# A selective-scan stage with another order of its jobs, one ScalarE function set, and a later gating

## The chip, the cores and the metric

One core of a Trainium2 chip runs the whole program in one launch. The metric is the device time of the launch in microseconds, the median of several runs; lower is better.

## The reference, cut to what matters

Six sublayers run on 2048 tokens of 256 features; the second of them is the selective scan that the change touches:

```python
proj = jnp.einsum('blh,oh->bol', x, W_in)
h, gate = jnp.split(proj, 2, axis=1)                 # 512 rows each
h = silu(causal_conv(h, conv_w) + conv_b)            # 4 taps, depthwise: u
ssm_p = jnp.einsum('bil,oi->blo', h, Wx)
ts, Bm, Cm = jnp.split(ssm_p, [128, 144], axis=-1)   # 128, 16, 16
ts, Bm, Cm = rms(ts), rms(Bm), rms(Cm)
delta = softplus(jnp.einsum('blr,ir->bil', ts, Wdt) + dt_bias)
# for every time t, with 16 states n for each of 512 rows i:
#   s = exp(delta * A) * s + delta * B * u ;  y = sum_n s * C
y = (y + D * u) * silu(gate)
return jnp.einsum('bil,hi->blh', y, Wout)
```

## The kernel before

The class Scan works on 4 chunks of 512 tokens; each chunk has 32 units, one for every state n (16) of each half of the 512 rows. In a unit ScalarE writes the decays exp(delta A) to PSUM (two instructions), GpSimd makes delta u B, VectorE runs the scan over 128x1024 elements and then weights the states with C, which TensorE has broadcast to a bank (`spread`), and TensorE adds the weighted states to banks 4 and 5 by a product with the identity. Beside that, after each unit's product TensorE does at most one job of the table JOBS through bank 7, in this order of units: an entry (name, ahead) is a product of this chunk (0), the next (1) or the one before (-1). The jobs are h (input product), v (convolution), g (gate product), xp (product with Wx), ms (mean of squares), dt (product with Wdt), out (output product), ln and rt (transposing and routing for the next stage). ScalarE takes a job's result one unit later, ahead of which it has issued the decays two units on. Softplus is relu(x) + log(1 + exp(-|x|)), for half of the rows at a time, with a correction for what 1 + e loses, on ScalarE and GpSimd. Every FIFO below is in program order, and bank 7 is handed from job to job.

Of the kernel before, what the change touches and what calls it, by code (L numbers as in the profile page):

```python
# [27 lines left out]
NCH = TOK // CHUNK  # L28
# [846 lines left out]
class Scan:  # L875
# [9 lines left out]
    N = NCH * UNITS  # L885
    NBUF = 4
    RING = 4
    BANK = 7
    NORM = (RANK, 2 * NST)
    JOBS = {0: ("dt2", 0), 1: ("out0", -1), 2: ("dt3", 0), 3: ("h0", 1), 4: ("out1", -1), 5: ("h1", 1),  # L890
# [4 lines left out]
    FIRST = ("h0", "h1", "v0", "v1", "h2", "h3", "v2", "v3", "xp0", "xp1", "ms0", "ms1", "g0", "dt0", "dt1", "g1")  # L895

    def __init__(self, k, tag, ins, before, tail, table):
# [122 lines left out]
    def pool(self, e):  # L1020
        e.wait_ge(self.s_load.sem, 16 * self.LOADS)
        e.memset(self.mean[0][:], 1.0 / RANK).then_inc(self.s_one.sem, 1)
        e.memset(self.eps[:], EPS).then_inc(self.s_one.sem, 1)
        e.memset(self.hp[:, :, :, 0:KCONV - 1], 0.0).then_inc(self.s_one.sem, 1)
        for m in range(IB):
            for tap in range(KCONV):
                e.tensor_scalar(self.taps[:, m, tap, :], self.k.ident[:], self.cw[:, m, tap:tap + 1], None,
                                ALU.mult).then_inc(self.s_diag.sem, 1)
        for m in range(IB):
            e.tensor_scalar(self.Dd[:, m, :], self.k.ident[:], self.D[:, m:m + 1], None,  # L1030
                            ALU.mult).then_inc(self.s_diag.sem, 1)

        def inputs(q):
            c, h, n = self.unit(q)
            if n == 0:
                e.wait_ge(self.s_dtu.sem, self.s_dtu.at(2 * c + h + 1))
            e.wait_ge(self.s_B[q % self.RING].sem, self.s_B[q % self.RING].at(16 * (q // self.RING + 1)))
            if q >= self.NBUF:
                e.wait_ge(self.s_y.sem, self.s_y.at(q - self.NBUF + 1))
            e.tensor_tensor(self.st[q % self.NBUF][:], self.dtu[:, 2 * h:2 * h + 2, :],  # L1040
                            self.Bs[:, q % self.RING, :].unsqueeze(1).broadcast_to([P, 2, CHUNK]),
                            ALU.mult).then_inc(self.s_m.sem, 1)

        for q in range(3):
            inputs(q)
        for q in range(self.N):
            c, r = divmod(q, self.UNITS)
            if r == 20 and c + 1 < NCH:
                self.normed(e, c + 1, 0)
            if r == 23 and c + 1 < NCH:  # L1050
                self.normed(e, c + 1, 1)
            if q + 3 < self.N:
                inputs(q + 3)
            if r in (4, 6, 8, 9):
                (self.lose, self.lost, self.step, self.times_u)[(4, 6, 8, 9).index(r)](e, c, 1)
            if r in (25, 26, 27, 28) and c + 1 < NCH:
                (self.lose, self.lost, self.step, self.times_u)[r - 25](e, c + 1, 0)
            if r in (5, 8) and c:
                self.tail.pool(e, c - 1, 0 if r == 5 else 2)
        for slot in (0, 2):  # L1060
            self.tail.pool(e, NCH - 1, slot)

# [59 lines left out]
    def tensor(self, e):  # L1122
# [85 lines left out]
        spread(0)  # L1208
        for q in range(self.N):
            c, h, n = self.unit(q)  # L1210
            if n == 0:
                if q:
                    e.wait_ge(self.s_yg.sem, self.s_yg.at(2 * c + h))
                for m in range(2):
                    x = e.matmul(ps[:, 4 + m, :], self.Dd[:, 2 * h + m, :], self.u(c, 2 * h + m), start=True, stop=False)
                x.then_inc(self.s_Du.sem, 1)
            e.wait_ge(self.s_z.sem, self.s_z.at(q + 1))
            if q + 1 < self.N:
                spread(q + 1)
            for m in range(2):  # L1220
                x = e.matmul(ps[:, 4 + m, :], k.ident[:], self.st[q % self.NBUF][:, m, :], start=False, stop=(n == NST - 1))  # L1221
            x.then_inc(self.s_y.sem, 1)
            if self.job(q):
                job(self.job(q), self.BANK)
# [4 lines left out]
    def scalar(self, e):  # L1229
        k, ps = self.k, self.k.psum  # L1230

        def take(it, bank):
            name, c = it
# [8 lines left out]
            elif name[0] == "v":  # L1242
                e.wait_ge(self.s_cv.sem, self.s_cv.at(n + 1))
                past = c - 1 - i // 2
                if past >= 0:
                    e.wait_ge(self.s_Du.sem, self.s_Du.at(2 * past + 1 + i // 2))
                    e.wait_ge(self.s_dtu.sem, self.s_dtu.at(2 * past + 1 + i // 2))
                    e.wait_ge(self.s_xp.sem, self.s_xp.at(2 * past + 2))
                e.activation(self.u(c, i), ps[:, bank, :], ACT.Silu, bias=self.cb[:, i:i + 1]).then_inc(self.s_u.sem, 1)
            elif name[0] == "g":  # L1250
                e.wait_ge(self.s_gin.sem, self.s_gin.at(n + 1))
                if c:
                    e.wait_ge(self.s_yg.sem, self.s_yg.at(2 * c - 1 + i // 2))
                e.activation(self.sg[:, i, :], ps[:, bank, :], ACT.Silu).then_inc(self.s_sg.sem, 1)
            elif name[0:2] == "xp":
                rows, n = self.NORM[i], 2 * c + i
                e.wait_ge(self.s_xp.sem, self.s_xp.at(n + 1))
# [9 lines left out]
            elif name[0:2] == "ms":  # L1267
                rows = self.NORM[i]
                e.wait_ge(self.s_ms.sem, self.s_ms.at(2 * c + i + 1))
                e.activation(self.sq[i][:], ps[0:rows, bank, :], ACT.Ln, bias=self.eps[0:rows, :]).then_inc(self.s_ln.sem, 1)  # L1270
                e.wait_ge(self.s_ln.sem, self.s_ln.at(2 * c + i + 1))
                e.activation(self.sq[i][:], self.sq[i][:], ACT.Exp, scale=-0.5).then_inc(self.s_rt.sem, 1)
            elif name[0:2] == "dt":
                e.wait_ge(self.s_dt.sem, self.s_dt.at(n + 1))
                if n >= 2 and i % 2 == 0:
                    e.wait_ge(self.s_t.sem, self.s_t.at(n // 2))
                e.activation(self.ax[:, i % 2, :], ps[:, bank, :], ACT.Abs, bias=self.dtb[:, i:i + 1]).then_inc(self.s_abs.sem, 1)
                e.activation(self.delta[:, i, :], ps[:, bank, :], ACT.Relu, bias=self.dtb[:, i:i + 1]).then_inc(self.s_relu.sem, 1)
                if i % 2:
                    e.wait_ge(self.s_abs.sem, self.s_abs.at(n + 1))  # L1280
                    e.activation(self.ax[:], self.ax[:], ACT.Exp, scale=-1.0).then_inc(self.s_e.sem, 1)
                    log(c, i // 2)
            elif name[0:2] == "ln":
                self.tail.home = ps[:, bank, :]
                self.tail.act(e, c, 2 * i + 1)
                self.tail.home = None
            elif name[0:2] == "rt":
                self.tail.home = ps[:, bank, :]
                self.tail.act(e, c, i)
                self.tail.home = None  # L1290
# [37 lines left out]
        for i, name in enumerate(self.FIRST):  # L1328
            take((name, 0), 4 + i % 4)
            if name == "g0":  # L1330
                rows_hi(0)
        for q in range(2):
            decays(q)
        for q in range(self.N):
            c, r = divmod(q, self.UNITS)
            if q + 2 < self.N:
                decays(q + 2)
            if q and self.job(q - 1):
                take(self.job(q - 1), self.BANK)
            if r in (7, 9) and c:  # L1340
                self.tail.act(e, c - 1, 0 if r == 7 else 2)
            if r == 25 and c + 1 < NCH:
                rows_hi(c + 1)
        self.tail.final(self.tail.act, e, self.next and self.next.lead_act)

    def vector(self, e):
# [33 lines left out]
        def low(c, p):  # L1380
            self.tail.home = ps[:, self.BANK, :]
            self.tail.low(e, c, p)
            self.tail.home = None
# [12 lines left out]
        for q in range(self.N):  # L1396
            c, r = divmod(q, self.UNITS)
            scan(q)
            if q and r % NST == 0:
                gate((q - 1) // self.UNITS, 0 if r else 1)  # L1400
            weigh(q)
            if c:
                if r in (2, 5):
                    add(c - 1, 0 if r == 2 else 1)
                if r in (3, 6):
                    self.tail.stats(e, c - 1, 0 if r == 3 else 1)
                if r in (15, 17):
                    low(c - 1, 0 if r == 15 else 1)
                if r == 28:
                    self.tail.choose(e, c - 1, ps[:, self.BANK, :])  # L1410
            if r == 26 and c + 1 < NCH:
                rows_lo(c + 1)
        gate(NCH - 1, 1)
        for p in range(2):
# [823 lines left out]
```

## Time and profile before

| what | us |
|---|---|
| median of 3 runs | 2141.36 |
| lowest and highest | 2135.8 and 2143.47 |
| the profiled execution | 2133.88 |
| its span in the trace | 2132.1 |
| TensorE busy in the span | 1869.4 (88%) |
| VectorE busy | 1344.8 (63%) |
| ScalarE busy | 967.4 (45%) |
| GpSimd busy | 571.4 (27%) |
| first and last start of a scan instruction | 584.0 and 1139.2 |

The shares are averages over six stages with different limits. The scan stage has its 128 scan instructions between 584 and 1141 us; what the change is worth is read from there. In a list of waits, "A <- B" is idle time of A's engine that ended when B was done: total, times, longest.

### The profile page before, as it was taken

How to read it: one execution, taken by the hardware profiler on the slowest of the kernel's cores; microseconds unless marked ns; L12 is line 12 of the kernel's file. 1: busy time of each engine (PE TensorE's matmuls, PEld its weight loads, DVE VectorE, ACT ScalarE, POOL GpSimd, SP SyncE). 2: the span in 40 equal slices, each digit the busy share in tenths (PEclk: the TensorE clock that was granted, in tenths of full speed). 3: DMA queues.
4: the chain of work that ended last, by engine and by line, in shares of the span. 5: the costliest groups of instructions: out<-in, count | busy, mean ns of one | idle time of the engine just before them, and what ended most of it. 6: DMA issues, size and time to landing. Idle time of an engine off the chain costs nothing.

```text
span 2132.1 us, 26287 instructions
## 1 busy us (share of the span) xinstructions
PE 1869.4 (88%) x9448; PEld 1416.3 (66%) x9448; DVE 1344.8 (63%) x1828; ACT 967.4 (45%) x1799; POOL 571.4 (27%) x386
## 2 busy tenths in 40 slices
PE   4799999996698698797866999999999976998898
PEld 2588888885243343443423888888888865777787
DVE  4656656575188888788995565665676453666433
ACT  1233333332577577477542332332333335887322
POOL 1500000003076767567771000000000023555000
PEclk9899999998899998898998999999999996999999
DMA  4343223210021211121121331322221015553000
GB/s 170 104 138 101 88 75 100 65 62 9 25 75 60 63 54 57 50 60 58 56 79 49 111 99 64 101 85 77 65 73 49 1 43 102 106 115 70 30 21 20
DMA packets 86892, 150.86 MB, mean 71 GB/s; under 512 B 14377, under 2 KB 24233, under 8 KB 86249
## 3 DMA queue, kind: packets, MB, share of 16 engines
q1 hardware_dynamic: 86760, 149.17, 24.1%
q8 instruction: 75, 1.23, 0.2%
q14 instruction: 57, 0.46, 0.1%
HBM read 134.84 MB, written 14.29 MB: 70 GB/s over the span
## 4 chain that ended last, share of the span: by engine, by line
PE 67%; DVE 13%; ACT 10%; issue 7%; POOL 2%; DMA 1%; SPq 1%; DVEq 0%; ACTq 0%; POOLq 0%
PE psum L159 18%; PE psum L160 17%; PE psum L161 17%; DVE scan_state L1358 6%; PE psum L1221 4%; PE psum L1137 2%; ACT attn_p L1833 2%; ACT attn_p L1828 2%; PE psum L1164 1%; DVE scan_state L1365 1%; ACT psum L1315 1%; DVE attn_neg_max L1905 1%; PE psum L1196 1%; PE psum L1145 1%; POOL scan_state L1040 1%
## 5 line engine op out<-in xcount | busy, mean ns | idle before, releaser
L1040 POOL TENSOR_TENSOR scan_state<-scan_delta_u,scan_B_rows 128x1024 f32<-128x1024 f32 x128 | 302.9, 2374 | 175.5 <-PE psum L1221 120.6
L159 PE MATMUL psum<-xnT_hi,moe_w_hi 128*128 128x512 f32 x800 | 317.1, 396 | 4.7 <-DVE moe_w_lo L700 4.7
L160 PE MATMUL psum<-xnT_lo,moe_w_hi 128*128 128x512 f32 x800 | 315.5, 394 | 0.0
L161 PE MATMUL psum<-xnT_hi,moe_w_lo 128*128 128x512 f32 x800 | 313.0, 391 | 0.0
L1358 DVE TENSOR_TENSOR_SCAN scan_state<-psum,scan_state 128x1024 f32<-128x1024 f32 x128 | 292.3, 2283 | 8.6 <-POOL scan_state L1040 6.0
L724 ACT ACTIVATE moe_hidden<-psum 128x512 f32<-128x512 f32 x200 | 119.6, 598 | 376.9 <-PE psum L161 376.9
L768 DVE TENSOR_TENSOR moe_gated_up<-moe_gate_rows,psum 128x512 f32<-128x512 f32 x200 | 137.6, 688 | 238.6 <-PE psum L161 154.2
L410 POOL TENSOR_SCALAR rstd<-mean_var 128x2 f32<-128x2 f32 x48 | 10.6, 220 | 1019.4 <-DVE mean_var L444 1018.9
L1221 PE MATMUL psum<-scan_state,ident 128*128 128x512 f32 x512 | 256.8, 626 | 0.0
L1315 ACT ACTIVATE psum<-scan_delta,scan_A 128x510 f32<-128x510 f32 x256 | 165.5, 679 | 160.2 <-DVE scan_state L1358 159.8
L159 PE MATMUL psum<-moe_w_hi,moe_hidden_hi 128*128 128x256 f32 x800 | 227.3, 284 | 9.2 <-DVE moe_hidden_lo L789 8.0
L161 PE MATMUL psum<-moe_w_hi,moe_hidden_lo 128*128 128x256 f32 x800 | 227.3, 284 | 0.0
L160 PE MATMUL psum<-moe_w_lo,moe_hidden_hi 128*128 128x256 f32 x800 | 227.2, 284 | 0.0
L728 ACT ACTIVATE moe_hidden_hi<-moe_hidden 128x512 fp32r<-128x512 f32 x200 | 126.5, 633 | 189.8 <-DVE moe_hidden L772 189.8
L789 DVE TENSOR_TENSOR moe_hidden_lo<-moe_hidden,moe_hidden_hi 128x512 fp32r<-128x512 f32 x200 | 138.3, 691 | 75.1 <-ACT moe_hidden_hi L728 73.9
L161 PEld LDWEIGHTS psum<-xnT_hi,moe_w_lo 128*128 128x128 f32 x800 | 151.4, 189 | 33.0
L159 PEld LDWEIGHTS psum<-xnT_hi,moe_w_hi 128*128 128x128 f32 x800 | 152.4, 191 | 31.4 <-issue 5.0
L1365 DVE TENSOR_TENSOR scan_state<-scan_state,psum 128x1024 f32<-128x1024 f32 x128 | 156.2, 1220 | 24.0 <-PE psum L1196 20.1
L160 PEld LDWEIGHTS psum<-xnT_lo,moe_w_hi 128*128 128x128 f32 x800 | 152.3, 190 | 24.1
L159 PEld LDWEIGHTS psum<-moe_w_hi,moe_hidden_hi 128*128 128x128 f32 x800 | 153.3, 192 | 21.3 <-DVE moe_hidden_lo L789 9.8
L1196 PE MATMUL psum<-scan_BC,scan_state_pick 128*128 128x512 f32 x128 | 76.2, 596 | 99.3 <-DVE scan_state L1365 95.9
L160 PEld LDWEIGHTS psum<-moe_w_lo,moe_hidden_hi 128*128 128x128 f32 x800 | 153.4, 192 | 7.2
(217 smaller groups left out, 3600.8 us busy)
## 6 DMA issues: line engine op xcount, KB each, us to landing
scan_B_rows<-scan_B SPq DMA_DIRECT2D x128, 256.0 KB, 3.1
moe_gate_rows<-gate_table SPq DMA_DIRECT2D x176, 128.0 KB, 2.9
moe_w_raw<-moe_pack SPq DMA_DIRECT2D x50, 384.0 KB, 3.8
attn_stack<-attn_rows SPq DMA_DIRECT2D x96, 128.0 KB, 5.3
moe_gate_rows<-gate_table SPq DMA_DIRECT2D x32, 224.0 KB, 3.1
ffn_w_raw<-ffn_pack SPq DMA_DIRECT2D x16, 384.0 KB, 3.5
moe_gate_rows<-gate_table SPq DMA_DIRECT2D x32, 160.0 KB, 2.7
moe_gate_rows<-gate_table SPq DMA_DIRECT2D x24, 192.0 KB, 2.9
```

Source lines behind the costliest of these rows:

```text
L159: e.matmul(out, wH, xH, start=start, stop=False)
L160: e.matmul(out, wH, xL, start=False, stop=False)
L161: return e.matmul(out, wL, xH, start=False, stop=stop)
L724: e.activation(self.hb[:, b, :], self.k.psum[:, 2 * b, :], ACT.Silu).then_inc(self.s_silu.sem, 1)
L728: e.activation(self.hH[:, b, :], self.hb[:, b, :], ACT.Copy).then_inc(self.s_hH.sem, 1)
L768: e.tensor_tensor(self.tu[:, b, :], self.gp[:, j % self.PIECES, :], k.psum[:, 2 * b + 1, :], ALU.mult).then_inc(self.s_tu.sem, 1)
L789: e.tensor_tensor(self.hL[:, b, :], self.hb[:, b, :], self.hH[:, b, :].bitcast(F32), ALU.subtract).then_inc(self.s_hL.sem, 1)
L1040: e.tensor_tensor(self.st[q % self.NBUF][:], self.dtu[:, 2 * h:2 * h + 2, :], self.Bs[:, q % self.RING, :].unsqueeze(1).broadcast_to([P, 2 ...
L1221: x = e.matmul(ps[:, 4 + m, :], k.ident[:], self.st[q % self.NBUF][:, m, :], start=False, stop=(n == NST - 1))
L1315: x = e.activation(ps[:, 2 * (q % 2) + m, :].rearrange("p (s t) -> p s t", s=2)[:, :, 1:], self.delta[:, i, :].rearrange("p (s t) -> p s t ...
L1358: e.tensor_tensor_scan(st, ps[:, b:b + 2, :].rearrange("p b t -> p (b t)"), st, 0.0, ALU.mult, ALU.add).then_inc(self.s_scan.sem, 1)
L1365: e.tensor_tensor(st[:], st[:], ps[:, 6, :].unsqueeze(1).broadcast_to([P, 2, CHUNK]), ALU.mult).then_inc(self.s_z.sem, 1)
```

## The change

The order of the jobs is another one, and the places at which VectorE, GpSimd and ScalarE take part in them move with it. A named function set that holds both exponential and logarithm is loaded behind each Silu. In the softplus the logarithm's piece (`log`) is no longer issued with the exponential's but at units 5 and 23 (and, for the first half of the first chunk, behind the job dt1 ahead of the first unit). At the two units of a chunk where a half's gating is due, VectorE weights the next unit's states first, and TensorE makes the broadcast of C for the following unit before it waits for the gating.

```diff
--- before.py
+++ after.py
@@ -885,13 +885,14 @@
     N = NCH * UNITS
     NBUF = 4
     RING = 4
+    BOTH = "natural_log_exp_and_others"
     BANK = 7
     NORM = (RANK, 2 * NST)
-    JOBS = {0: ("dt2", 0), 1: ("out0", -1), 2: ("dt3", 0), 3: ("h0", 1), 4: ("out1", -1), 5: ("h1", 1),
-            6: ("v0", 1), 7: ("g2", 0), 8: ("h2", 1), 9: ("v1", 1), 10: ("h3", 1), 11: ("v2", 1), 12: ("g3", 0),
-            13: ("ln0", -1), 14: ("v3", 1), 15: ("ln1", -1), 17: ("xp0", 1), 18: ("g0", 1), 19: ("ms0", 1),
-            20: ("xp1", 1), 21: ("rt4", -1), 22: ("ms1", 1), 23: ("dt0", 1), 24: ("dt1", 1), 26: ("g1", 1),
-            27: ("rt5", -1), 30: ("rt6", -1)}
+    JOBS = {0: ("h0", 1), 1: ("dt2", 0), 2: ("out0", -1), 3: ("dt3", 0), 4: ("h1", 1), 5: ("v0", 1), 7: ("v1", 1),
+            8: ("h2", 1), 9: ("out1", -1), 10: ("h3", 1), 11: ("ln0", -1), 12: ("v2", 1), 13: ("v3", 1),
+            15: ("xp0", 1), 17: ("ms0", 1), 18: ("ln1", -1), 19: ("xp1", 1), 20: ("dt0", 1), 21: ("dt1", 1),
+            22: ("ms1", 1), 23: ("g2", 0), 24: ("rt4", -1), 25: ("g3", 0), 26: ("g0", 1), 27: ("rt5", -1),
+            30: ("rt6", -1), 31: ("g1", 1)}
     FIRST = ("h0", "h1", "v0", "v1", "h2", "h3", "v2", "v3", "xp0", "xp1", "ms0", "ms1", "g0", "dt0", "dt1", "g1")
 
     def __init__(self, k, tag, ins, before, tail, table):
@@ -1045,18 +1046,18 @@
             inputs(q)
         for q in range(self.N):
             c, r = divmod(q, self.UNITS)
-            if r == 20 and c + 1 < NCH:
+            if r == 19 and c + 1 < NCH:
                 self.normed(e, c + 1, 0)
-            if r == 23 and c + 1 < NCH:
+            if r == 24 and c + 1 < NCH:
                 self.normed(e, c + 1, 1)
             if q + 3 < self.N:
                 inputs(q + 3)
-            if r in (4, 6, 8, 9):
-                (self.lose, self.lost, self.step, self.times_u)[(4, 6, 8, 9).index(r)](e, c, 1)
-            if r in (25, 26, 27, 28) and c + 1 < NCH:
-                (self.lose, self.lost, self.step, self.times_u)[r - 25](e, c + 1, 0)
-            if r in (5, 8) and c:
-                self.tail.pool(e, c - 1, 0 if r == 5 else 2)
+            if r in (6, 8, 9, 11):
+                (self.lose, self.lost, self.step, self.times_u)[(6, 8, 9, 11).index(r)](e, c, 1)
+            if r in (24, 25, 26, 28) and c + 1 < NCH:
+                (self.lose, self.lost, self.step, self.times_u)[(24, 25, 26, 28).index(r)](e, c + 1, 0)
+            if r in (7, 14) and c:
+                self.tail.pool(e, c - 1, 0 if r == 7 else 2)
         for slot in (0, 2):
             self.tail.pool(e, NCH - 1, slot)
 
@@ -1208,15 +1209,18 @@
         spread(0)
         for q in range(self.N):
             c, h, n = self.unit(q)
+            if n == 0 and q:
+                e.wait_ge(self.s_z.sem, self.s_z.at(q + 1))
+                spread(q + 1)
+                e.wait_ge(self.s_yg.sem, self.s_yg.at(2 * c + h))
             if n == 0:
-                if q:
-                    e.wait_ge(self.s_yg.sem, self.s_yg.at(2 * c + h))
                 for m in range(2):
                     x = e.matmul(ps[:, 4 + m, :], self.Dd[:, 2 * h + m, :], self.u(c, 2 * h + m), start=True, stop=False)
                 x.then_inc(self.s_Du.sem, 1)
-            e.wait_ge(self.s_z.sem, self.s_z.at(q + 1))
-            if q + 1 < self.N:
-                spread(q + 1)
+            if n or not q:
+                e.wait_ge(self.s_z.sem, self.s_z.at(q + 1))
+                if q + 1 < self.N:
+                    spread(q + 1)
             for m in range(2):
                 x = e.matmul(ps[:, 4 + m, :], k.ident[:], self.st[q % self.NBUF][:, m, :], start=False, stop=(n == NST - 1))
             x.then_inc(self.s_y.sem, 1)
@@ -1247,11 +1251,14 @@
                     e.wait_ge(self.s_dtu.sem, self.s_dtu.at(2 * past + 1 + i // 2))
                     e.wait_ge(self.s_xp.sem, self.s_xp.at(2 * past + 2))
                 e.activation(self.u(c, i), ps[:, bank, :], ACT.Silu, bias=self.cb[:, i:i + 1]).then_inc(self.s_u.sem, 1)
+                if c or i == 3:
+                    e.preload_act_table_set(self.BOTH)
             elif name[0] == "g":
                 e.wait_ge(self.s_gin.sem, self.s_gin.at(n + 1))
                 if c:
                     e.wait_ge(self.s_yg.sem, self.s_yg.at(2 * c - 1 + i // 2))
                 e.activation(self.sg[:, i, :], ps[:, bank, :], ACT.Silu).then_inc(self.s_sg.sem, 1)
+                e.preload_act_table_set(self.BOTH)
             elif name[0:2] == "xp":
                 rows, n = self.NORM[i], 2 * c + i
                 e.wait_ge(self.s_xp.sem, self.s_xp.at(n + 1))
@@ -1279,7 +1286,6 @@
                 if i % 2:
                     e.wait_ge(self.s_abs.sem, self.s_abs.at(n + 1))
                     e.activation(self.ax[:], self.ax[:], ACT.Exp, scale=-1.0).then_inc(self.s_e.sem, 1)
-                    log(c, i // 2)
             elif name[0:2] == "ln":
                 self.tail.home = ps[:, bank, :]
                 self.tail.act(e, c, 2 * i + 1)
@@ -1329,16 +1335,24 @@
             take((name, 0), 4 + i % 4)
             if name == "g0":
                 rows_hi(0)
+            if name == "dt1":
+                log(0, 0)
         for q in range(2):
             decays(q)
         for q in range(self.N):
             c, r = divmod(q, self.UNITS)
             if q + 2 < self.N:
                 decays(q + 2)
-            if q and self.job(q - 1):
+            if q and self.job(q - 1) and r != 28:
                 take(self.job(q - 1), self.BANK)
-            if r in (7, 9) and c:
-                self.tail.act(e, c - 1, 0 if r == 7 else 2)
+            if r == 29 and self.job(q - 2):
+                take(self.job(q - 2), self.BANK)
+            if r == 5:
+                log(c, 1)
+            if r == 23 and c + 1 < NCH:
+                log(c + 1, 0)
+            if r in (9, 16) and c:
+                self.tail.act(e, c - 1, 0 if r == 9 else 2)
             if r == 25 and c + 1 < NCH:
                 rows_hi(c + 1)
         self.tail.final(self.tail.act, e, self.next and self.next.lead_act)
@@ -1396,19 +1410,18 @@
         for q in range(self.N):
             c, r = divmod(q, self.UNITS)
             scan(q)
+            if c and r in (4, 11):
+                add(c - 1, 0 if r == 4 else 1)
+            if c and r in (13, 20):
+                low(c - 1, 0 if r == 13 else 1)
+            weigh(q)
             if q and r % NST == 0:
                 gate((q - 1) // self.UNITS, 0 if r else 1)
-            weigh(q)
-            if c:
-                if r in (2, 5):
-                    add(c - 1, 0 if r == 2 else 1)
-                if r in (3, 6):
-                    self.tail.stats(e, c - 1, 0 if r == 3 else 1)
-                if r in (15, 17):
-                    low(c - 1, 0 if r == 15 else 1)
-                if r == 28:
-                    self.tail.choose(e, c - 1, ps[:, self.BANK, :])
-            if r == 26 and c + 1 < NCH:
+            if c and r in (5, 12):
+                self.tail.stats(e, c - 1, 0 if r == 5 else 1)
+            if c and r == 29:
+                self.tail.choose(e, c - 1, ps[:, self.BANK, :])
+            if r == 27 and c + 1 < NCH:
                 rows_lo(c + 1)
         gate(NCH - 1, 1)
         for p in range(2):
```

## Rows read from the trace of the kernel before

**Rows 1.** Busy time by stretch of the scan stage, columns as in the first line.
```profile
core 0: us, PE busy (x) PEld busy (x) DVE busy (x) ACT busy (x) POOL busy (x), PEclk, DMA share, GB/s
584.00:695.70 111.70, 97.46 (x247) 45.37 (x247) 94.56 (x56) 85.73 (x111) 78.56 (x35) 0.96 0.21 68
695.70:839.50 143.80, 119.99 (x320) 58.89 (x320) 118.21 (x80) 100.11 (x133) 98.63 (x51) 0.96 0.19 59
839.50:983.00 143.50, 119.91 (x315) 59.48 (x314) 118.47 (x97) 92.79 (x124) 92.51 (x48) 0.92 0.19 54
983.00:1143.00 160.00, 112.56 (x288) 52.75 (x289) 145.71 (x132) 79.96 (x113) 110.21 (x54) 0.93 0.18 56
```

**Rows 2.** Waits in 560 to 1200 us: total us, times, longest.
```profile
...
DVE X L1378 <- PE psum L1164: 31.7, 8, 7.5
...
DVE scan_state L1365 <- PE psum L1196: 20.1, 13, 2.5
...
DVE scan_BC L1351 <- ACT scan_BC L1324: 12.5, 4, 3.6
...
DVE scan_gated L1373 <- PE psum L1221: 11.5, 4, 3.5
...
DVE row_stats L369 <- PE psum L324: 9.1, 3, 4.6
...
DVE scan_state L1358 <- POOL scan_state L1040: 6.0, 7, 2.5
```

**Rows 3.** Chain of waits in 680 to 840 us: start, us, what.
```profile
...
680.18 1.28 ACT L1270
...
690.99 1.28 ACT L1301
```

## The prediction

> VectorE bounds the scan: in its two full middle chunks it is busy 118.21 of 143.80 us and 118.47 of 143.50 us, and in the stretches on either side 94.56 of 111.70 and 145.71 of 160.00; TensorE's busy time, 119.99 and 119.91 us, lies just as high, so jobs that crowd together make VectorE wait [rows 1]. VectorE's idle time is thus 17.1, 25.6, 25.0 and 14.3 us, 82 us in all, and that is the most that a better order can give.
>
> The named waits of VectorE are: for the output product before the addition 31.7 us, for C's broadcast before the weighting 20.1, for the high half of B and C 12.5, for the last product before gating 11.5, for the routing's logits 9.1 and for GpSimd's inputs 6.0 [rows 2]. The change aims at each. The additions come two or three units after their product's job instead of one, so about 24 of the 31.7 us go (the last chunk's two additions keep theirs). The gating has a weighting ahead of it, the low half and the routing come a unit later: some 9, 6 and 6 us. Of the 20.1 us I count on only 5, since units 5 to 15 still hold four convolutions, an output product and an input product of 3.4 us each, and here TensorE gets behind. Sum 50 us; I take 15 back for waits that reappear at another place. Ahead of the first scan ScalarE's chain of logarithms and exponentials loses about four of its table loads of 1.28 us, some 4 us of the end; inside the chunks its loads stay off VectorE's path [rows 3]. In all 50 - 15 + 4 = 39 us, 2141 - 39 = 2102 us.
>
> The strongest way to the other side is that softplus's second piece and two crowded convolutions at units 12 and 13 starve GpSimd's inputs, the new waits cost 60 us against 54 saved, and the time comes out at 2147 us.
>
> I predict 2102 us, range 2084 to 2125; chance of faster 0.91, same 0.05, slower 0.04.

## The result and the profile after

The changed kernel took 2089.19 us (median of 4 runs, 2079.26 to 2089.43) against 2138.58 us of the kernel before in the same comparison: a ratio of 0.9757, 95% interval 0.9719 to 0.9795. The profiled execution has a span of 2087.6 us (before 2132.1). The scan stage gave it: from the first scan instruction's start to the last one's, 584.0 to 1139.2 us became 581.3 to 1090.4, 555.2 us to 509.1, so 46.1 us went there. Ahead of it, from the start of the first square to the first scan, 584.0 - 552.2 = 31.8 us became 581.3 - 556.1 = 25.2 us, 6.6 less. The stage before ended 3.9 us later, and the stretch from the last scan's start to the end of the span grew from 992.9 to 997.2 us: 46.1 + 6.6 - 3.9 - 4.3 = 44.5 us of the span. Those two stretches, where no instruction is changed, differ by as much between the other profiles too (the first square starts between 549.9 and 558.5 us, and the last stretch takes 991.9 to 1000.3 us), so the scan stage is the sharper measure below.

Busy time over the scan stage, the kernel before in the first row and the changed kernel in the second, with columns as in [rows 1]:

```profile
core 0: us, PE busy (x) PEld busy (x) DVE busy (x) ACT busy (x) POOL busy (x), PEclk, DMA share, GB/s
584.00:1141.60 557.60, 448.52 (x1165) 216.04 (x1166) 475.77 (x362) 358.58 (x478) 379.91 (x185) 0.94 0.19 59
581.30:1092.80 511.50, 439.29 (x1165) 215.25 (x1166) 481.59 (x362) 324.39 (x451) 379.40 (x185) 0.95 0.21 64
```

VectorE is idle for 511.5 - 481.6 = 29.9 us, where before it was idle for 557.6 - 475.8 = 81.8 us. The idle time fell by 51.9 us, but VectorE's busy time rose by 5.8 us, although its instructions are the same. ScalarE's busy time fell by 34.2 us.

The waits that answer to [rows 2], in 500 to 1160 us of the changed kernel (total us, times, longest):

```profile
DVE scan_state L1379 <- PE psum L1197: 17.2, 18, 2.0
...
DVE X L1392 <- PE psum L1165: 12.5, 6, 3.9
...
DVE row_stats L369 <- PE psum L324: 4.7, 1, 4.7
...
DVE scan_gated L1387 <- PE psum L1225: 4.4, 2, 3.7
...
DVE scan_BC L1365 <- ACT scan_BC L1330: 3.2, 1, 3.2
```

With 2.5 us for GpSimd's inputs (6.0 before) they sum to 44.5 us, where the six of before summed to 90.9: 46.4 us less. The largest fall is that of the wait for the output product, from 31.7 to 12.5 us; most of what remains of it, of the gating's 4.4 and of the logits' 4.7, belongs to the last chunk's end, which the change leaves as it was. Inside the stage alone (584 to 1141.6 us before, 581.3 to 1092.8 us after) the six came to 74.3 us and come to 25.3.

Where VectorE's busy time rose is one instruction, the low half of B and C: 15.2 us for three instead of 7.3 (the rest, with overlaps counted once, fell by 2). First its row (shortest, median and longest duration in ns, first and last start), then its place among its neighbours in VectorE's timeline and in GpSimd's (start, us, instruction):

```profile
L1365 DVE TENSOR_TENSOR scan_BC<-scan_weighted,scan_BC x4: 681/2450/10341, 567.2 to 952.9; 32x512 fp32r<-32x512 f32 x4
```

```profile
683.32 1.22 DVE L1379 TENSOR_TENSOR scan_state<-scan_state,psum 128x1024 f32<-128x1024 f32 x1
684.57 10.34 DVE L1365 TENSOR_TENSOR scan_BC<-scan_weighted,scan_BC 32x512 fp32r<-32x512 f32 x1
694.94 2.29 DVE L1372 TENSOR_TENSOR_SCAN scan_state<-psum,scan_state 128x1024 f32<-128x1024 f32 x1
```

```profile
682.78 2.35 POOL L1041 TENSOR_TENSOR scan_state<-scan_delta_u,scan_B_rows 128x1024 f32<-128x1024 f32 x1
685.09 2.38 POOL L1084 TENSOR_TENSOR scan_delta<-scan_delta,scan_log 128x1024 f32<-128x1024 f32 x1
687.43 4.63 POOL L1041 TENSOR_TENSOR scan_state<-scan_delta_u,scan_B_rows 128x1024 f32<-128x1024 f32 x2
692.04 2.33 POOL L1092 TENSOR_TENSOR scan_delta_u<-scan_delta,scan_u 128x1024 f32<-128x1024 f32 x1
```

The same instruction takes 0.68 us ahead of the first scan, where GpSimd idles. Here it starts while GpSimd works, and it ends at 694.91 us, half a microsecond after the last of five GpSimd instructions (the third row holds two) that follow each other without a gap. The scan, the weighting and the gating have one input in PSUM and keep their time. Beside the low half only the routing's small subtraction (128x64, once a chunk) has both inputs in SBUF, and its time varies too, from 0.22 to 1.51 us inside the stage of the kernel before. In the other two chunks the low half took 2.45 us. I call it held where it takes over 9 us. In the kernel before it got through each time, in VectorE's timeline and in GpSimd's:

```profile
694.98 2.42 DVE L1351 TENSOR_TENSOR scan_BC<-scan_weighted,scan_BC 32x512 fp32r<-32x512 f32 x1 [3.58 <-ACT scan_BC L1324]
```

```profile
694.51 2.35 POOL L1071 TENSOR_TENSOR scan_lost<-scan_exp,scan_lost 128x1024 f32<-128x1024 f32 x1 [2.12 <-ACT scan_lost L1303]
696.81 2.79 POOL L1040 TENSOR_TENSOR scan_state<-scan_delta_u,scan_B_rows 128x1024 f32<-128x1024 f32 x1
```

Here it ends half a microsecond after the one GpSimd instruction that was running, and GpSimd's next one is the longer one, 2.79 us.

### The profile page after: what moved, and what is told of

It reads as the page before. It is cut to its first block, busy times and chain, and to the rows that moved or that the text cites. A ratio compares the mean times of both kernels' runs of the same rounds, so it can differ in the third digit from the quotient of the medians.

```text
span 2087.6 us, 26257 instructions
## 1 busy us (share of the span) xinstructions
PE 1864.1 (89%) x9448; PEld 1417.8 (68%) x9448; DVE 1351.8 (65%) x1828; ACT 928.1 (44%) x1769; POOL 570.2 (27%) x386
## 4 chain that ended last, share of the span: by engine, by line
PE 69%; DVE 14%; ACT 8%; issue 6%; POOL 1%; DMA 1%; SPq 1%; DVEq 0%; ACTq 0%; POOLq 0%
PE psum L159 18%; PE psum L160 18%; PE psum L161 18%; DVE scan_state L1372 6%; PE psum L1225 4%; PE psum L1138 3%; ACT attn_p L1846 2%; ACT attn_p L1841 2%; PE psum L1165 1%; DVE scan_state L1379 1%; DVE attn_neg_max L1918 1%; PE psum L1146 1%; PE psum L1197 1%; PE psum L276 1%; PE psum L1688 1%
## 5 line engine op out<-in xcount | busy, mean ns | idle before, releaser
L159 PE MATMUL psum<-moe_w_hi,moe_hidden_hi 128*128 128x256 f32 x800 | 227.2, 284 | 11.8 <-DVE moe_hidden_lo L789 10.6
L161 PEld LDWEIGHTS psum<-xnT_hi,moe_w_lo 128*128 128x128 f32 x800 | 151.6, 190 | 33.5
L159 PEld LDWEIGHTS psum<-xnT_hi,moe_w_hi 128*128 128x128 f32 x800 | 152.3, 190 | 30.6 <-issue 4.1
L1379 DVE TENSOR_TENSOR scan_state<-scan_state,psum 128x1024 f32<-128x1024 f32 x128 | 156.2, 1220 | 20.6 <-PE psum L1197 17.2
L1225 PEld LDWEIGHTS psum<-scan_state,ident 128*128 128x128 f32 x512 | 103.4, 202 | 85.3 <-issue 78.4
```

Source lines behind the costliest of these rows:

```text
L159: e.matmul(out, wH, xH, start=start, stop=False)
L161: return e.matmul(out, wL, xH, start=False, stop=stop)
L1379: e.tensor_tensor(st[:], st[:], ps[:, 6, :].unsqueeze(1).broadcast_to([P, 2, CHUNK]), ALU.mult).then_inc(self.s_z.sem, 1)
```

## The experiments

Each run is compared with runs of the kernel before on the same chip. The column "scan stage" is from the first to the last start of a scan instruction in the profile; "three low halves" is the summed time of VectorE's low-half instruction in the three later chunks; "rest" is their difference. The kernel before took 2138.58 us beside the changed kernel, 2133.37 us beside the next four of the table and 2136.38 us beside the last four. So where two medians of different comparisons are subtracted below, the ratios say it too, and they can differ by some 6 us: the changed kernel's own interval is 8 us to either side. The rest takes every held microsecond for lost; it is not quite so, as moving the instruction shows below (35.9 us less for it shortened the stage by 30.7).

| kernel | median us | ratio to before | scan stage us | three low halves us | rest us |
|---|---|---|---|---|---|
| before | 2138.58 | 1 | 555.2 | 7.3 | 547.9 |
| changed | 2089.19 | 0.9757 (0.9719 to 0.9795) | 509.1 | 15.2 | 493.9 |
| order alone | 2155.27 | 1.0093 (1.0077 to 1.0110) | 572.7 | 38.8 | 533.9 |
| function set alone | 2110.05 | 0.9896 (0.9870 to 0.9922) | 536.0 | 7.4 | 528.6 |
| changed, gating put back | 2108.69 | 0.9879 (0.9861 to 0.9897) | 525.4 | 30.6 | 494.8 |
| changed, function set put back | 2103.24 | 0.9845 (0.9826 to 0.9864) | 518.7 | 6.4 | 512.3 |
| changed, softplus in one piece | 2115.79 | 0.9908 (0.9881 to 0.9934) | 538.8 | 38.4 | 500.4 |
| order alone, low half at unit 30 | 2130.33 | 0.9976 (0.9960 to 0.9992) | 542.0 | 2.9 | 539.1 |
| changed, low half at unit 30 | 2070.94 | 0.9700 (0.9679 to 0.9721) | 498.8 | 3.4 | 495.4 |
| changed, gating put back, low half at unit 30 | 2077.92 | 0.9732 (0.9707 to 0.9757) | 502.1 | 3.4 | 498.7 |

### The order alone

The kernel before with the new table of jobs and the new units for their consumers on VectorE, ScalarE and GpSimd; the function loads, the softplus in one piece, the gating and TensorE's broadcast stay as before.

```diff
+    JOBS = {0: ("h0", 1), 1: ("dt2", 0), 2: ("out0", -1), 3: ("dt3", 0), 4: ("h1", 1), 5: ("v0", 1), 7: ("v1", 1),
...
             scan(q)
+            if c and r in (4, 11):
+                add(c - 1, 0 if r == 4 else 1)
+            if c and r in (13, 20):
+                low(c - 1, 0 if r == 13 else 1)
             if q and r % NST == 0:
                 gate((q - 1) // self.UNITS, 0 if r else 1)
             weigh(q)
```

> The kernel before with the order of the jobs and the places of their consumers changed alone; function loads, softplus in one piece and gating stay as before. Placement theory (VectorE stopped waiting because each product now comes two or more units ahead of its consumer): most of the gain is here, about 35 of 49 us, so 2104 us, VectorE's wait for the output product falls from 24.0 us to about 5 and its wait for the high half of B and C from 10.7 to about 0. Function-set theory (the 29 table loads that went, 37 us of ScalarE, made the gain): at most 12 us here, 2127 us or more. Gating theory (the weighting and C's broadcast ahead of the gating made it): at most 20 us here, 2119 us or more.

Measured: 2155.27 us, 22 us slower than the 2133.37 us of before beside it. No theory had that. The waits that the placement was to remove did go, but others came (584 us to the stage's end):

```profile
DVE scan_state L1367 <- PE psum L1196: 36.6, 22, 4.8
DVE scan_state L1360 <- ACT psum L1315: 19.3, 7, 3.1
...
DVE X L1380 <- PE psum L1164: 3.1, 2, 1.6
```

and all three low halves were held: 13.01, 12.73 and 13.05 us. One chunk's timelines of ScalarE and VectorE show both:

```profile
684.53 1.06 ACT L1297 ACTIVATE scan_lost<-scan_exp 128x1024 f32<-128x1024 f32 x1
685.61 1.28 ACT L1301 ACT_TABLE_LOAD   x1
686.90 1.06 ACT L1301 ACTIVATE scan_log<-scan_lost 128x1024 f32<-128x1024 f32 x1
687.99 1.06 ACT L1303 ACTIVATE scan_lost<-scan_lost 128x1024 f32<-128x1024 f32 x1
689.07 1.28 ACT L1315 ACT_TABLE_LOAD   x1
690.36 1.30 ACT L1315 ACTIVATE psum<-scan_delta,scan_A 128x510 f32<-128x510 f32 x2
```

```profile
691.69 2.29 DVE L1360 TENSOR_TENSOR_SCAN scan_state<-psum,scan_state 128x1024 f32<-128x1024 f32 x1 [3.12 <-ACT psum L1315]
...
705.33 13.01 DVE L1353 TENSOR_TENSOR scan_BC<-scan_weighted,scan_BC 32x512 fp32r<-32x512 f32 x1
```

The softplus in one piece with its two loads keeps ScalarE from 682.29 to 690.36 us, and the scan that needs the decays behind it comes 3.12 us late.

### The function set alone

The kernel before with these lines and the set's name, and nothing else:

```diff
                 e.activation(self.u(c, i), ps[:, bank, :], ACT.Silu, ...).then_inc(self.s_u.sem, 1)
+                if c or i == 3:
+                    e.preload_act_table_set(self.BOTH)
...
                 e.activation(self.sg[:, i, :], ps[:, bank, :], ACT.Silu).then_inc(self.s_sg.sem, 1)
+                e.preload_act_table_set(self.BOTH)
```

> The kernel before with the two loads of the common function set behind Silu added alone. Function-set theory: 30 us or more faster, about 2105 us. Placement theory: the stretch ahead of the first scan loses four loads, 5 to 7 us, and inside the chunks the wait for the high half of B and C loses some, since ScalarE comes to it sooner; in all 8 to 15 us, about 2127 us, with the wait for the output product still at about 24 us.

Measured: 2110.05 us, 23 us faster than before, between the two theories and more than placement allowed: 6.6 us from the first square to the first scan (577.6 - 552.4 = 25.2) and 19.2 us inside the stage. GpSimd's and VectorE's waits in it (577 to 1116 us for GpSimd, 570 to 1170 for VectorE, which leaves out the wait of 3.2 us before the first high half):

```profile
POOL scan_weighted L1066 <- ACT scan_squares L1276: 18.3, 6, 3.8
```

```profile
DVE X L1382 <- PE psum L1165: 24.7, 8, 3.9
...
DVE scan_BC L1355 <- ACT scan_BC L1328: 7.7, 3, 2.6
```

Against [rows 2] the wait for the output product lost 7.0 us and its longest case fell from 7.5 to 3.9. Inside the stage the wait for the high half of B and C fell from 10.7 to 7.7 us, that for the broadcast from 20.1 to 17.3, that for GpSimd's inputs from 6.0 to 2.5, and the one wait for decays, 2.5 us, went. With the 7.0 these are 18.8 of the 19.2 us. The timelines of the kernel before say how loads reached VectorE through TensorE:

```profile
738.52 1.06 ACT L1303 ACTIVATE scan_lost<-scan_lost 128x1024 f32<-128x1024 f32 x1
739.59 1.28 ACT L1315 ACT_TABLE_LOAD   x1
740.88 1.30 ACT L1315 ACTIVATE psum<-scan_delta,scan_A 128x510 f32<-128x510 f32 x2
742.12 0.58 ACT L1240 ACTIVATE scan_conv_in<-psum 128x512 f32<-128x512 f32 x1
```

```profile
742.75 5.26 PE L1164 MATMUL psum<-scan_Wout,scan_gated 128*128 128x256 f32 x16 [3.21 <-ACT scan_conv_in L1240]
```

ScalarE empties bank 7 only behind the softplus's two loads and the decays, and the output product, which VectorE waits for, starts 3.21 us late. From softplus's first instruction (732.83 us) to the start of the copy that empties the bank (742.12) it is 9.29 us; in the kernel with the set alone the same stretch, from 720.59 to 727.18 us, is 6.59 us; of the 2.70 us between them the two loads are 2.56.

### The changed kernel with the function set put back

The two loads behind Silu removed, all else changed, so ScalarE switches between exponential and logarithm again.

```diff
-                if c or i == 3:
-                    e.preload_act_table_set(self.BOTH)
...
-                e.preload_act_table_set(self.BOTH)
```

> The changed kernel without the two loads of the common set, so that exponential and logarithm each load their own set again. Function-set theory: 25 us or more slower, 2115 us or more. Placement theory: 29 or so more loads of 1.28 us, mostly in ScalarE's idle time; 6 us ahead of the first scan and a few inside, about 2098 us.

Measured: 2103.24 us, between the two theories, some 14 us above the changed kernel in medians of two comparisons and 19 by the ratios. The profile has 88 table loads between 480 and 1170 us instead of 58 and no held low half; the rest of the stage is 18.4 us longer (512.3 against 493.9), while the profiled time differs by 13.8 us since the changed kernel has one held low half. Here the new wait is the scan's for its decays:

```profile
DVE scan_state L1369 <- ACT psum L1318: 19.9, 10, 4.6
```

Its longest case has four loads on ScalarE ahead of the decays (ScalarE's timeline, then VectorE's):

```profile
677.06 1.28 ACT L1274 ACT_TABLE_LOAD   x1
...
679.05 1.28 ACT L1276 ACT_TABLE_LOAD   x1
...
681.94 1.28 ACT L1304 ACT_TABLE_LOAD   x1
...
685.40 1.28 ACT L1318 ACT_TABLE_LOAD   x1
686.69 1.30 ACT L1318 ACTIVATE psum<-scan_delta,scan_A 128x510 f32<-128x510 f32 x2
```

```profile
688.02 2.29 DVE L1369 TENSOR_TENSOR_SCAN scan_state<-psum,scan_state 128x1024 f32<-128x1024 f32 x1 [4.65 <-ACT psum L1318]
```

In the changed kernel the scan waits for decays once, 0.3 us.

### The changed kernel with the gating put back

```diff
             scan(q)
...
+            if q and r % NST == 0:
+                gate((q - 1) // self.UNITS, 0 if r else 1)
             weigh(q)
-            if q and r % NST == 0:
-                gate((q - 1) // self.UNITS, 0 if r else 1)
```

On TensorE the wait for the gating stands ahead of the broadcast again, as in the kernel before.

> The changed kernel with the gating put back ahead of the next weighting, and TensorE's broadcast of C behind its wait for the gating. Placement theory: seven gatings again wait for the product before them and the next broadcast comes late, 1 to 2 us each, 8 to 12 us in all, about 2098 us. Gating theory: 25 us or more, 2114 us or more.

Measured: 2108.69 us, 19.5 us above the changed kernel (26 by the ratios), between the theories. The profile shows what it was: its three low halves took 10.31, 10.17 and 10.12 us, 15.4 us more than the changed kernel's, and the rest of the stage only 0.9 us more. To test that reading, the low half had to be moved.

### The low half of B and C at unit 30: three kernels

One edit on top of the order alone, the changed kernel, and the changed kernel with the gating put back. At unit 30 GpSimd's run of extra instructions (units 24 to 28) is over or at its end.

```diff
-            if r == 27 and c + 1 < NCH:
+            if r == 30 and c + 1 < NCH:
                 rows_lo(c + 1)
```

> The kernel before with the new order of jobs alone, and VectorE's low half of B and C moved from unit 27 to unit 30, behind GpSimd's unbroken run of instructions. Hold theory (order alone was 22 us slower than before since this one instruction, with both operands in SBUF, stood 13.0, 12.7 and 9.6 us behind GpSimd's run): it takes 2.5 us or less three times, some 28 us go, 2127 us. Rival (the order is slow because ScalarE, with all its table loads, comes late with decays and jobs, and the hold only took up slack): at most 8 us go, 2147 us or more.

> The changed kernel with VectorE's low half of B and C moved from unit 27 to unit 30. Hold theory: the one instruction of 10.3 us falls to 2.5 us or less, 8 us go, 2081 us. Rival (slack elsewhere takes it up): 2089 us as before.

> The changed kernel with the gating put back ahead of the next weighting, and with VectorE's low half of B and C at unit 30. Hold theory: of the 19 us that the gating put back alone cost, 15 were two more held instructions, so this one is only about 4 us above the changed kernel with the low half at unit 30: 2085 us. Rival (the gating's place itself is worth the 19 us): 2100 us.

(The 9.6 us for the third instruction of the order alone was read from a stretch that cut it off; it took 13.05.)

Measured: 2130.33, 2070.94 and 2077.92 us. The first is near the hold theory's 2127 us, the second below both of its forecasts, and the third 7 us above the second, where the hold theory had 4 and its rival 19. The low half was not held in any of them; in the changed kernel with this edit it took 2.02 us once and 0.68 us twice:

```profile
640.00:735.00 95.00, 2.02 (x1) 1.00 0.21 68
770.00:880.00 110.00, 0.68 (x1) 0.95 0.20 65
900.00:1030.00 130.00, 0.68 (x1) 0.96 0.22 69
```

(columns: VectorE busy with this line, granted TensorE clock, DMA share, GB/s). For the order alone the edit is worth 25 us of the median, 30.7 us of the stage, where the low halves lost 35.9. For the changed kernel it is worth 18 us between the medians of two comparisons but 12 by the ratios, and 16.1 us of the span; in the profile the stage lost 10.3 us and the low halves 11.8, and the other 5.8 us of the span lie outside the stage (1.2 ahead of it, 4.6 behind it, where other profiles differ by as much; the granted TensorE clock behind it is 0.96 instead of 0.95 and TensorE is busy there for 914.67 instead of 919.75 us). For the gating put back the edit took the stage from 525.4 to 502.1 us; against the changed kernel with the same edit the gating's place is then worth 3.3 us of the stage and 7 us of the median.

### The changed kernel with the softplus in one piece

```diff
                     e.activation(self.ax[:], self.ax[:], ACT.Exp, scale=-1.0).then_inc(self.s_e.sem, 1)
+                    log(c, i // 2)
...
-            if r == 5:
-                log(c, 1)
-            if r == 23 and c + 1 < NCH:
-                log(c + 1, 0)
```

> The changed kernel with the softplus in one piece again, its logarithm issued right behind its exponential. The piece adds 3.2 us to ScalarE's stretch between two pairs of decays. If the split carries part of the gain: VectorE's scan waits for decays two times a chunk, 1 to 2 us each, 8 to 12 us in all, 2099 us; if it carries none: 2089 us, within 3 us, as long as the held instructions stay one.

Measured: 2115.79 us, 26.6 us above the changed kernel (32 by the ratios), more than either branch allowed, and by another way: the scan waited 1.3 us for decays in the whole stage, but the low half fell earlier into GpSimd's run and was held in all three chunks, 13.20, 13.22 and 11.94 us, together 23.2 us more than in the changed kernel. In the first of them VectorE came to it 5.9 us behind the start of GpSimd's first softplus instruction, at 679.93 against 674.04 us, where in the changed kernel it was 8.8 us (684.57 against 675.78). The rest of the stage grew by 6.5 us, with VectorE's wait for the broadcast of C at 22.7 instead of 17.2 us.

## Why the time came out faster, and where the forecast was off

**The main cause.** The forecast said 2102 us, by 50 us of VectorE's waits removed through later consumers, 15 us given back and 4 us ahead of the first scan. The kernel took 2089.19 us against 2138.58. VectorE bounds the scan stage, and its idle time there fell from 81.8 to 29.9 us. The cause is the new order together with ScalarE's relief, not the order by itself. The table has the time from the first to the last start of a scan instruction without the time of the VectorE instruction that makes the low half of B and C, which GpSimd can hold up ("rest"), and three waits of VectorE inside the stage, all in us:

| kernel | rest | for C's broadcast | for the decays | for the output product |
|---|---|---|---|---|
| before | 547.9 | 20.1 | 2.5 | 24.0 |
| common function set alone | 528.6 | 17.3 | 0 | 17.0 |
| order alone | 533.9 | 36.6 | 19.3 | 3.1 |
| order, softplus in two pieces, later gating | 512.3 | 17.2 | 19.9 | 3.9 |
| order, later gating, common set | 500.4 | 22.7 | 1.3 | 4.8 |
| all of the change | 493.9 | 17.2 | 0.3 | 4.8 |

The order takes the wait for the output product away, and alone it brings others: for the decays, which the common set takes off ScalarE's path (19.9 to 0.3 us), and for the broadcast, which falls again with either the set or the split. The set is worth 19 us in the old order and 18 in the changed kernel; order, split and gating are worth 36 us without the set and 35 with it: these two parts add up. Of the 36 us the order alone gives 14, or 9 where the low half is moved out of GpSimd's way (539.1 us), and then 5 us of the median (2130.33 us, a ratio of 0.9976). Inside the new order the set and the split stand in for each other: with softplus in one piece the set, with the later gating, is worth 33.5 us (533.9 to 500.4), with the split 18.

**The waits named ahead.** The forecast took the waits for the output product, the high half of B and C, the gating, the logits, the broadcast and GpSimd's inputs, 90.9 us, and had 50 us of them go. They fell to 44.5 us, by 46.4: the output product from 31.7 to 12.5 (forecast 24 less, measured 19 less), the high half from 12.5 to 3.2, the gating from 11.5 to 4.4, the logits from 9.1 to 4.7, the broadcast from 20.1 to 17.2 (forecast 5 less, measured 3), GpSimd's inputs from 6.0 to 2.5, which the forecast did not count. The sum of this step held, by the right mechanism where the output product is concerned; but the set alone takes 16 us off these waits inside the stage as well. Two readings in it were off: the additions come two units after their job and not two or three, and the product of 3.4 us that it called an input product is the product with Wx; an input product is six instructions in under 2 us.

**The step that failed: ScalarE's table loads.** The forecast said that inside the chunks the loads stay off VectorE's path, and gave them 4 us ahead of the first scan alone. With the two loads of the common set added alone the kernel took 2110.05 us, 23 us less than before; in its profile 6.6 us of that lay ahead of the first scan and 19.2 us inside the stage, where 18.8 us of VectorE's waits went. The loads delay what frees bank 7, the one bank that every job's product passes through: in the kernel before, the output product began 3.21 us late behind ScalarE's 1.28 us load, decays and copy, and VectorE waited for that product; with the set alone ScalarE came to that copy 2.70 us sooner. The forecast put those waits down to the order alone. The chain of waits of the kernel before had already run through such loads, one of 1.28 us at 690.99 us ahead of softplus's logarithm among them, and the waiting engine's name, TensorE's product, hid ScalarE behind it. The changed kernel without the common set shows how near the other terms were: its stage is 36.5 us shorter than before, where the forecast had 50 - 15 = 35, with 50.7 us of the named waits gone (74.3 to 23.6 inside the stage) and 17.4 us come back as waits for decays. The set then gave 18.4 us that the forecast did not have. That its sum still came near the measured time is in part luck, as the held instruction, 8.8 us more than without the set, and 8.2 us outside the stage went the other way: 36.5 + 18.4 - 8.8 + 6.6 - 8.2 = 44.5 us of the profiled span. ScalarE is busy for 64% of the stage (358.58 of 557.60 us) and still on the path, for it serves deadlines, not an average.

The Trainium skill, "ScalarE: Activation LUTs", section "Table sets: the hidden batching unit", says that a logarithm and an exponential need one load together, as one named set has both. The trace agrees: between 480 and 1160 us there are 87 loads of 1283 ns before and 58 after, one of which belongs to the next stage, so 30 went.

**The second miss: nothing for a held instruction.** The forecast took 15 us back for waits that would reappear. In the changed kernel none did, as the common set had taken the new ones off; instead VectorE's busy time rose, since one instruction of 0.68 us that reads two operands from SBUF, the low half of B and C, stood 10.34 us in the midst of GpSimd's unbroken instructions. The three such instructions together took 15.2 us instead of 7.3. With the order alone they took 38.8 us and the kernel 22 us more than before (2155.27 us); the same kernel with this instruction three units later took 2.9 us for them and 2130.33 us in all. On the changed kernel the same move gave 2070.94 us, a ratio to before of 0.9700 instead of 0.9757, and a stage 10.3 us shorter.

The Trainium skill, "SBUF — State Buffer", section "SBUF: two separate sides", states that VectorE and GpSimd share a pair of ports by an exclusive lock, held for a whole instruction, and that a VectorE operation with two SBUF inputs takes part in it. The trace agrees in that VectorE's instruction, which started while GpSimd's was running, is the one held, and it shows more than one instruction of waiting: VectorE was kept over the ends of four GpSimd instructions, the first at 685.1 us, to the end of the fifth at 694.4 us, where no gap lay between them.

**Gating behind the next product with C.** Put back ahead of the next weighting, it seemed to cost 19.5 us (2108.69 us). Almost all was the held instruction, 30.6 instead of 15.2 us for its three. With that instruction out of the way in both kernels, the gating's place is worth 3.3 us of the stage, 498.8 against 502.1 us, and 7 us of the medians, 2070.94 against 2077.92. The forecast gave 9 us of the wait for gating to this place. The wait fell by 7.1 us, but with the order alone it was already down from 9.1 to 2.9 us inside the stage, so the size is near for another reason.

**Softplus in two pieces.** The forecast gave it no gain and feared that it would starve GpSimd. Put back in one piece, the kernel took 2115.79 us, 26.6 us more; its stage is 29.7 us longer, 23.2 us of it the three held instructions and 6.5 us the rest. So most of what the split gives here is that the low half gets through in two chunks of three, which nothing in the change aimed at. VectorE's wait for GpSimd's inputs is 2.5 us in the changed kernel, so the feared starving did not come.

**Ahead of the first scan.** Forecast 4 us. From the first square's start to the first scan it is 584.0 - 552.2 = 31.8 us before and 581.3 - 556.1 = 25.2 us after, 6.6 us less. Nine loads lie in that stretch before and four after, and five loads of 1.28 us are 6.4 us; the forecast counted four and some 4 us. It goes with the set: with the set alone it is 25.2 us too, and 31.8 us in the changed kernel without it (586.5 - 554.7). As the stage before ended later this time, only 2.7 us of it show in the first scan's start.

**What stays open.** What decides whether the low half is held no trace here shows. Held ones started 0.2 to 2.0 us after the start of the GpSimd instruction then running, and those that got through beside GpSimd 0.5 to 1.4 us after it: with the order alone one that started 1.4 us after it was held, in the changed kernel without the common set one that did the same got through. The fourth run of the changed kernel was 10 us faster than the other three; one held instruction less would make about 8 us, but that run has no trace, and the changed kernel without the common set, with none held in its profile, has a fourth run 8 us faster too. How much the later low half brought to the changed kernel is known only roughly: 10.3 us by the stage, 12 by the ratios, 18 by the medians of two comparisons, where the instruction itself lost 11.8. And the clock is not separated out: over the stage the granted TensorE clock was 0.94 before and 0.95 in the changed kernel, 0.91 with the order alone and 0.94 with its low half moved, 0.97 in the changed kernel with its low half moved, and TensorE's busy time for the same products went from 448.52 to 439.29 and to 431.50 us.

## What to carry to other kernels

When an engine waits for a product, ask what kept the product's engine, one step further back: a function load of 1.28 us on an engine that is 64% busy delayed a buffer's release, then a product, then the engine that counts. Judge an order of jobs only together with the lengths of the blocks on the engine that empties the buffers: the same order was worth 9 to 14 us of the stage with long ScalarE blocks and, together with shorter ones and the later gating, 35. And look for busy time that rises on an unchanged instruction: here a VectorE instruction with two SBUF inputs beside an unbroken run of GpSimd took 10 us and more, and moving it by three units shortened the stage by 10 us, and by 31 with the order alone.

## What the runs showed of the hardware

- VectorE's 32x512 instruction with two SBUF inputs took 0.68 us with GpSimd idle, up to 2.5 us where it got through beside GpSimd's work, and 10.1 to 13.2 us in 10 of the 27 cases that the nine profiles other than that of the kernel before have in their later chunks. In all ten GpSimd worked without a gap, VectorE's instruction ended half a microsecond after the last of GpSimd's run (694.91 against 694.37 us in the changed kernel), and GpSimd's instructions kept their 2.3 to 2.4 us; the loss was VectorE's alone. Where it got through beside a running instruction of GpSimd's in the kernel before, it ended half a microsecond after that one (697.40 against 696.86 us), and GpSimd's next took 2.79 us.
- A switch of ScalarE's function set costs 1.30 us from end to start between dependent instructions here, the load of 1.28 us and little more: in the kernel before a logarithm ends at 558.88 us, the load runs from 558.90 to 560.18 and the exponential starts at 560.19. By the Trainium skill, "ScalarE: Activation LUTs", section "What ACT_TABLE_LOAD costs", each switch would cost about 2.66 us with its drain; the measurement decides here. Inside the scan stage 78 loads became 52, and 26 x 1.28 = 33.3 us is nearly all of the 34.2 us by which ScalarE's busy time fell there.
